# Graph attention over 8192 nodes: each 2 MB adjacency transfer sent as two transfers of 64 partitions

**Trace summary.** One profiled execution on the slowest core, in us unless ns is written; L12 is line 12 of the kernel. 1 busy time (PEld: TensorE's weight loads), 2 busy tenths in 40 slices (PEclk: granted clock), 3 DMA queues, 4 the chain that ended last, 5 costly groups with the idle time before them and its releaser, 6 DMA issues.

```text
span 761.9 us, 16438 instructions
## 1 busy us (share of the span) xinstructions
PE 353.2 (46%) x6364; PEld 306.4 (40%) x6364; DVE 446.1 (59%) x1784; ACT 593.9 (78%) x497; POOL 415.8 (55%) x403
## 2 busy tenths in 40 slices
PE   5931322636263353625346362633537264385354
PEld 4821212526152352615235261523427153375244
DVE  5594327374563837456383745637374584859896
ACT  2895667796978879696887969697786968779875
POOL 1010576637275573727557373756737377775753
PEclk9955555757557575755756575575756556577657
DMA  8999999999999999999999999999999999999951
GB/s 345 428 422 428 419 402 410 404 421 406 415 409 407 417 404 414 406 413 408 404 415 405 410 405 412 409 405 409 403 393 407 402 409 401 399 385 414 405 220 35
DMA packets 34286, 299.56 MB, mean 393 GB/s; under 512 B 9242, under 2 KB 11306, under 8 KB 17056
## 3 DMA queue, kind: packets, MB, share of 16 engines
q1 hardware_dynamic: 21312, 276.97, 88.7%
q0 software_dynamic: 12896, 21.54, 8.0%
HBM read 298.32 MB, written 8.45 MB: 403 GB/s over the span
## 4 chain that ended last, share of the span: by engine, by line
DMA 66%; ACT 20%; issue 8%; DVE 3%; PE 3%; ACTq 0%; DVEq 0%
DMA adj_ring<-adj_t 66%; ACT mask_ring L442 14%; ACT L451 2%; ACT agg L452 2%; ACT expd L451 1%; PE psum L1097 1%; ACT x_turn L486 1%; PE psum L1146 1%; PE psum L1084 1%; DVE pack_tmp L562 0%; DVE pack_sum L565 0%; ACT L459 0%; PE psum L1112 0%; ACT L486 0%; DVE spread L799 0%
## 5 line engine op out<-in xcount | busy, mean ns | idle before, releaser
L442 ACT ACTIVATE mask_ring<-adj_ring,half 128x2048 bf16<-128x2048 int32 x256 | 498.2, 1999 | 139.4 <-DMA adj_ring<-adj_t 137.5
L414 POOL DMA_INDIRECT vals<-table,nbr_i x320 | 346.0, 1081 | 262.5 <-DVE nbr_i L674 141.6
L1112 PE MATMUL psum<-pack,mask_ring 128*128 128x8 bf16 x4096 | 147.3, 168 | 371.4 <-ACT mask_ring L442 371.3
L1112 PEld LDWEIGHTS psum<-pack,mask_ring 128*128 128x128 bf16 x4096 | 129.0, 103 | 410.8 <-ACT mask_ring L442 404.7
L623 DVE MAX8 word<-psum 128x8 f32<-128x512 f32 x64 | 44.7, 698 | 123.4 <-PE psum L1112 114.2
L1146 PE MATMUL psum<-vals,ident 128*128 128x129 f32 x640 | 112.9, 337 | 3.3 <-DVE vals L786 3.1
L1146 PEld LDWEIGHTS psum<-vals,ident 128*128 128x128 f32 x640 | 101.3, 244 | 3.6 <-DVE vals L786 3.3
L420 POOL DMA_INDIRECT vals<-table,over_i x64 | 64.0, 1001 | 24.5 <-issue 19.8
L628 DVE MAX8 word<-left 128x8 f32<-128x512 f32 x64 | 44.5, 695 | 2.2
L786 DVE TENSOR_TENSOR vals<-vals,wgt 128x2580 f32<-128x2580 f32 (+2 forms) x19 | 44.8, 2359 | 0.7
L625 DVE MATCH_REPLACE8 left<-word,psum 128x512 f32<-128x512 f32 x64 | 43.6, 681 | 0.0
(11 more groups left out here) (133 smaller groups left out, 486.7 us busy)
## 6 DMA issues: line engine op xcount, KB each, us to landing
adj_ring<-adj_t SPq DMA_DIRECT2D x127, 2048.0 KB
vals<-table,nbr_i POOLq DMA_INDIRECT x320
table<-vals POOLq DMA_DIRECT2D x4, 1040.0 KB, 20.3
x_all<-x SPq DMA_DIRECT2D x8, 512.0 KB, 6.5
out<-x_all SPq DMA_DIRECT2D x1, 3328.0 KB
adj_ring<-adj_t SPq DMA_DIRECT2D x2, 1024.0 KB, 18.0
vals<-table,over_i POOLq DMA_INDIRECT x64, 6.8
out<-x_all SPq DMA_DIRECT2D x5, 128.0 KB
```

Source lines behind the costliest of these rows:

```text
L414: nc.gpsimd.indirect_dma_start(out=found[:, k, t, s, :], out_offset=None, in_=table, in_offset=bass.IndirectOffsetOnAxis(ap=nbr_i[:, k, t, ...
L442: nc.scalar.activation(mask_ring[:, n % RM].rearrange("p q i -> p (q i)"), adj_ring[:, m % RA, n % DS * CJ:(n % DS + 1) * CJ].rearrange("p ...
L1112: op = nc.tensor.matmul(psum[:, it % 4, at:at + WJ], mask_ring[:, n % RM, q, :], pack[:, :], start=False, stop=True, skip_group_check=True)
```

**Starting point.**

- time, median of 3 runs: 764.47 us (763.16 to 765.29)
- the profiled execution: 763.93 us, span 761.9 us
- TensorE, weight loads: 353.2 us (46%), 306.4 us (40%)
- VectorE: 446.1 us (59%)
- ScalarE: 593.9 us (78%)
- GpSimd: 415.8 us (55%)
- moved by the DMA engines: 299.56 MB, mean 393 GB/s
- share of the chain that ended last: DMA 66%, ScalarE 20%, issue 8%

**Computes.**

```python
Wh = h @ W                                  # h = x: 8192 x 128, W: 128 x 128
Wh1 = Wh @ a[:OUT_F, :]
Wh2 = Wh @ a[OUT_F:, :]
e = leaky_relu(Wh1 + Wh2.T, 0.2)            # 8192 x 8192
attention = where(adj > 0, e, -9e15)        # adj: 8192 x 8192 int32, a share of 0.000488 are ones
attention = softmax(attention, axis=1)
h_prime = attention @ Wh
x = layernorm(x + elu(h_prime), axis=-1)    # 8192 x 128
```

**Patch.** Every adjacency transfer but the last goes as two, one for partitions 0 to 63 and one for partitions 64 to 127. Each has 64 rows of 16 KB. Both raise the slot's semaphore by 16, and ScalarE waits for 32 in place of 16. The last slot's two transfers, cut along the row, stay as they were.

```diff
                 if m < NT * DC - 1:
-                    sp.dma_start(adj_ring[:, slot].rearrange("p q i -> p (q i)"), adj_t[m]).then_inc(s_adj[slot], 16)
+                    for p in (slice(0, P // 2), slice(P // 2, P)):
+                        sp.dma_start(adj_ring[p, slot].rearrange("p q i -> p (q i)"), adj_t[m][p]
+                                     ).then_inc(s_adj[slot], 16)
...
                 if n == NT * CH - 1:
                     act.wait_ge(s_adj_last, 16)
                 else:
-                    act.wait_ge(s_adj[m % RA], m // RA * 16 + 16)
+                    act.wait_ge(s_adj[m % RA], m // RA * 32 + (32 if m < NT * DC - 1 else 16))
```

**Predicted.** The prediction took the DMA engines to bound the kernel: 1256 us adjacency at half pace, 61 us gathers and some 50 us head and tail give 1370 us; with a third of the extra 606 us won back, about 1200 us, range 766 to 1370 us.

**Effect.** The edit cost 54.9% of the run time.

The changed kernel takes 1186.75 us (median of 5 runs, 1181.37 to 1276.68) against 764.44 us before; the ratio is 1.549, with a 95% interval of 1.547 to 1.551. The ratio goes by the three shorter executions, 1181.37 to 1186.75 us; the other two lie over 1.5% above the fastest. The profiled execution took 1200.93 us (span 1198.9 us) and is one of these two. With this change the time of one and the same kernel varies far more than before; what sets it in a given execution was not found.

A forecast was written before the change was run, and what follows sets the result against it.

The forecast's parts named there:

- The step that the DMA engines bound the kernel: DMA engines, 60 to 730 us: always busy at 406 to 420 GB/s, so rate changes reach the end almost whole.
- The step that 127 more issues and completions cost little: SyncE's adjacency queue: 127 more issues, on a queue that waits anyway, and 127 more completions cost little; no time given.
- Main cause: Adjacency writes: at each moment all 16 engines aim at one half of the partitions, where before they wrote all 128.
- Half of the partitions take data at half of the pace: Adjacency writes into SBUF: 266 MB at half of 424 GB/s take 1256 us if the engines stay in step.
- The sum for engines in step: Whole kernel without drift: adjacency 1256 us, gathers 61 us, head and tail some 50 us, together 1370 us.
- what drift wins back: Engines drifting into different halves: a third of the extra 606 us won back or overlapped, giving about 1200 us.
- 61 us for the gathers: Gathers' share of DMA engine time: 8.0% of 761.9, added to the adjacency's time.
- some 50 us for head and tail: Head and tail of the kernel: some 50 us added to the adjacency and the gathers.
- Drift between the halves wins time back: Adjacency transfers: engines drift, some in the lower half while others are in the upper, winning part of the loss back.
- The strongest other way: Four queued slots: engines drift apart for good, both halves always being filled, 765 us; with neighbours, four chances in ten.
- its neighbours: Times up to 790 us, from the added completions; sharing four chances in ten with the 765 us outcome.
- two transfers on the two halves serialize: Transfers to the two partition halves: the Trainium skill's statement, cited in the prediction; no profile row showed 64-partition transfers.

**Why the prediction was right, and what its sum only guessed.**

The forecast was 1200 us, with a range of 766 to 1370 us, and slower as the likeliest outcome (0.78); measured were 1186.75 us. The direction and the main cause were right, one step was too loose, and the closeness of the number was luck, as the terms below show.

- **The step that the DMA engines bound the kernel, so that any loss of rate reaches the end: right.** ScalarE's wait for the adjacency grew from 137.5 to 572.4 us, by 434.9 us, and the span by 437.0 us.
- **The step that 127 more issues and completions cost little: right.** With the same number of transfers, to the even and then the odd partitions, from the same HBM addresses, the kernel took 764.57 us, 1.0004 of before (0.9994 to 1.0014).
- **Main cause, right: writes that all aim at one half of the range of partitions run at half the pace.** At 100 to 140 us the engines moved 217 GB/s at a full busy share, where they had moved 408 before, and a 16 KB row took 1228 ns in place of 619. Spreading the same 64 rows over the whole range gave all of it back; keeping them in one half, on every fourth partition, gave nothing back (1260.19 us, 1214.98 to 1290.25).
- On that cause the Trainium skill, "SBUF — State Buffer", section "Door 1: The DMA port swizzle", states that partitions 0 to 63 reach 8 of 16 ports, of 27.2 GB/s each, 218 GB/s in all. The traces agree: 213 to 217 GB/s in the early stretches with halves. By its map the even partitions reach all 16 and partitions 0, 4, .. 60 only 8; the runs with them agree too, 764.57 and 1260.19 us.
- **"Half of the partitions take data at half of the pace" was too loose.** It reads as one capacity of the half, to be had by whoever writes. When eight engines wrote the lower half alone, their second packets still took 1.18 to 1.40 us, though eight at full pace would have asked no more than the 214 GB/s that sixteen then got. And with eight engines held back by 4.8 us at the start, so that eight wrote the upper half while eight wrote the lower one, packets took 1.08 to 1.29 us and the rate was 213 GB/s. The traces show engines hindering others of the same eight.
- **The sum for engines in step, 1370 us, less what drift wins back.** The sum was 266 MB at half of 424 GB/s, 1256 us, with 61 us for the gathers and some 50 us for head and tail. The prediction takes a third of the extra 606 us as won back, which is 202 us and would give 1168 us; the forecast of 1200 us takes off only 170 us, and neither figure came from a trace. Measured were 183 us below the sum (1370 - 1187). The terms moved both ways: SyncE's queue, with the adjacency and some other loads and stores, took 90.9% of the 16 engines' time in a span of 1198.9 us, 1090 us, and GpSimd's, with the gathers, 7.4% or 89 us in place of 61, since its packets became slower too. To come within 13 us of the median was luck, when executions of this one kernel lay 95 us apart.
- **Drift between the halves wins time back: borne out, its size and its way not foreseen.** Packets fell from 1228 ns at 100 us to 856 ns at 900 us while the 32 semaphore events of a slot, one for each engine and each of its two transfers, spread over 12 to 16 us in place of 6.2; with the upper half's transfers left out packets stayed at 1268 to 1294 ns up to 740 us. But that some engines are in the other half is not enough, as the two groups of eight show, and a wider spread did not always mean a higher rate: 20.1 us went with 230 GB/s in the kernel with the eight engines held back, 12.4 us with 306 GB/s in the changed kernel. Which engines have to part is not shown.
- **The strongest other way, that engines part for good, both halves are always being filled and the time is 765 us, had four chances in ten with its neighbours and did not come about.** The rate began at 215 GB/s and needed some 400 us to rise at all; the best of 40 slices of the span reached 343 GB/s. Nor would both halves being filled have been enough by itself, as the 213 GB/s with eight engines in each half show.
- The Trainium skill, "SBUF — State Buffer", section "Can I just issue two DMAs to hit both halves?", says that two transfers on the two halves serialize. The trace agrees for the first 400 us or so (211 to 227 GB/s from 100 to 440 us); in a long queue it no longer holds in full, with 306 GB/s at 900 us.

**What to carry to other kernels.**

When a transfer has to be cut, cut it so that each piece still spans all the partitions: by columns, or by every second partition, not into a lower and an upper half. By every second partition it cost nothing here (764.72 us), by columns 1.0% (772.34 us). Queued neighbours don't make up for a piece that lies in one half: with the next piece for the other half behind it and four slots in flight, the kernel took 1186.75 us. In a profile the sign is a full DMA share with half the GB/s, and packets of the same size that take twice as long.

**What the runs showed of the hardware that was not expected.**

- Transfers to 64 partitions run at full rate when these are the even or the odd ones: 426 GB/s at 20 to 30 us, 611 to 618 ns for a 16 KB packet.
- With transfers by halves, the time is no longer steady: 1181 to 1277 us in five runs of the changed kernel, 1215 to 1290 us with every fourth partition of one half, against 763 to 766 us before. That the engines drift apart in another way each time is a likely reason; one trace of each kernel can't show it.
- In a full queue a completion costs next to nothing: 127 more transfers with unchanged rows left the time at 1.0004 of before (0.9994 to 1.0014). Rows of 8 KB in place of 16 KB cost 1.0% (772.34 us).
- The other queue is slowed as well. At 100 to 140 us the gathers' packets of 4160 B took 313 ns (median) in the changed kernel against 173 before, and the median time to landing of 64 of the gathers went from 6.8 to 14.3 us.
- Eight engines in each half can be as slow as sixteen in one. With eight engines held back by 4.8 us, and so in the other half than the rest, the rate at 20 to 30 us was 213 GB/s, against 215 in the changed kernel.
